# Exponentials after the next step's copies, factors and choices moved within the late steps, one-hots on VectorE, single scatters

**Profile.** The page is one execution under the profiler, slowest core; times in us unless marked ns, Lnnn a source line. Parts: engine busy times, 40 slices in busy tenths (PEclk is TensorE's granted clock), DMA queues, the critical chain, the costliest instruction groups (busy, mean ns, idle before and its releaser), DMA issues. The chain is left out here.

```text
span 1663.7 us, 31014 instructions
## 1 busy us (share of the span) xinstructions
PE 1512.2 (91%) x11103; PEld 1318.9 (79%) x11104; DVE 927.0 (56%) x1748; ACT 735.3 (44%) x1480; POOL 844.9 (51%) x985
## 2 busy tenths in 40 slices
PE   7898778999999999998954999999999979999986
PEld 5576767888888888877744988898999869999975
DVE  3756546777766776777765444533333654443361
ACT  2444445555555545555435444432332543343341
POOL 1444444655556556678732446552443656453242
PEclk9999989999999999999976999999999989999998
DMA  6111211221222112222112324342343433442121
GB/s 241 47 47 57 68 52 52 71 70 59 78 77 72 58 60 76 70 94 91 63 55 68 91 57 117 88 104 66 77 89 58 108 85 87 95 109 46 29 40 23
DMA packets 63596, 124.58 MB, mean 75 GB/s; under 512 B 13231, under 2 KB 13647, under 8 KB 62920
## 3 DMA queue, kind: packets, MB, share of 16 engines
q1 hardware_dynamic: 45184, 92.54, 16.8%
q0 software_dynamic: 17920, 29.31, 10.4%
q10 hardware_dynamic: 328, 0.50, 0.1%
HBM read 89.02 MB, written 46.27 MB: 81 GB/s over the span
## 5 line engine op out<-in xcount | busy, mean ns | idle before, releaser
L1361 PEld LDWEIGHTS hidden_ps<-gT,w 128*128 128x128 f32 x2880 | 349.8, 191 | 8.9 <-ACT hT L1280 4.0
L1361 PE MATMUL hidden_ps<-gT,w 128*128 128x256 f32 x2880 | 352.2, 284 | 5.0 <-ACT hT L1280 3.1
L1390 PE MATMUL expert_ps<-w,hT 128*128 128x512 f32 x1440 | 342.6, 398 | 8.1 <-DVE og L1330 8.1
L1390 PEld LDWEIGHTS expert_ps<-w,hT 128*128 128x128 f32 x1440 | 273.0, 191 | 66.1 <-DVE og L1330 8.5
L1305 DVE TENSOR_TENSOR hT<-gl,hT 128x512 fp32r<-128x512 f32 x160 | 130.5, 825 | 249.9 <-ACT hT L1280 244.0
L1165 POOL TENSOR_TENSOR w<-raw,w 128x1024 fp32r<-128x1024 f32 x64 | 155.1, 2435 | 200.2 <-ACT w L1159 199.5
L1278 ACT ACTIVATE gl<-hidden_ps 128x512 f32<-128x512 f32 x160 | 95.7, 598 | 333.9 <-PE hidden_ps L1361 185.1
L1262 POOL DMA_INDIRECT out_dram<-og,idx x80 | 130.3, 1629 | 154.5 <-DVE og L1330 140.9
L1330 DVE TENSOR_SCALAR og<-expert_ps,kept 128x512 f32<-128x512 f32 x80 | 59.1, 749 | 159.7 <-PE expert_ps L1390 156.4
L1288 ACT ACTIVATE gT<-yk 128x256 fp32r<-128x256 f32 x160 | 66.9, 418 | 109.1 <-DVE yk L1316 104.3
L1034 PE MATMUL main_ps<-wqkv_hi,zT 128*128 128x512 f32 x256 | 109.0, 441 | 4.8 <-DVE h L811 4.8
(11 more groups left out here) (179 smaller groups left out, 3214.0 us busy)
## 6 DMA issues: line engine op xcount, KB each, us to landing
raw<-L_ffn_moe_w_dram SPq DMA_DIRECT2D x64, 512.0 KB
normed_tokens<-h SPq DMA_DIRECT2D x128, 65.0 KB
xa<-x_dram SPq DMA_DIRECT2D x32, 256.0 KB, 2.7
xc<-x_dram SPq DMA_DIRECT2D x32, 256.0 KB, 3.0
attended_rows<-x SPq DMA_DIRECT2D x32, 256.0 KB, 2.0
fx<-attended_rows SPq DMA_DIRECT2D x128, 64.0 KB
out_dram<-fx SPq DMA_DIRECT2D x128, 64.0 KB
fx<-qkv_rows_dram SPq DMA_DIRECT2D x1, 1536.0 KB, 6.7
```

Of the source, the lines that this page charges most:

```text
L1361: last = pe.matmul(pH[:, q, f * W:(f + 1) * W], w1[p][l][:, k, cols], xT[g.s % 2][r][:, k, :], start=k == 0 and n == 0, stop=k == KT - 1 a ...
L1390: last = pe.matmul(pY[:, k, :], hT[par][l][:, f, k * P:(k + 1) * P], w2[p][r][:, f, :], start=f == 0 and n == 0, stop=f == FT - 1 and n == 2)
```

**Timings so far.**

| | before |
|---|---|
| median of 3 runs | 1667.84 us |
| profiled execution, its span | 1665.54 us, 1663.7 us |
| mean granted TensorE clock | 0.963 |
| TensorE busy | 1512.2 us (91%) |
| VectorE, ScalarE, GpSimd busy | 927.0, 735.3, 844.9 us |

**Computes.**

```python
x = x + xattn(layernorm(x), ctx)                 # 16 heads of 32, 77 keys, bias, output projection
h = layernorm(x)
h1 = h + attention(layernorm1(h)) @ proj         # over the 8 sequences, 16 heads, 4 key/value groups
y = layernorm2(h1)
top_p, top_i = top_k(softmax(y @ router), 2)     # shares made to sum to 1
order = argsort(expert of each choice, stable)   # place within the expert; places >= 1280 are dropped
fc1 = gelu(einsum('ech,ehf->ecf', xt, moe_w1))   # xt: rows gathered by expert
fc2 = einsum('ecf,efh->ech', fc1, moe_w2)
out = x + h1 + zeros.at[token].add(fc2 * share)
```

**Modification.**

- In steps up to FF, the exponentials of a step come after the next step's copies of transposed x and of transposed shares on ScalarE, and the copy of the attention output's high half comes before them. x's statistics and factors are made a step earlier.
- Steps after LATE make z's statistics (VectorE) and factors (GpSimd) near the head of the step; both factors come from one power. The gap's maximum and its exponential are moved within the step.
- The routing choice is made in three parts, at steps 46, 50 and 52, and its counting in the last steps; the first expert's weight pieces are loaded in other steps.
- The one-hots are all made by VectorE, from float16 operands, in a layout with the batch's eight tiles innermost.
- Gathers and scatters of the two blocks of a group have their own semaphores, and each block is scattered when it is ready.

```diff
-CHOICES = ((LATE, 0, 9), (LATE + 2, 9, 18), (LATE + 6, 18, 24), (LATE + 10, 24, 28), (STEPS - 2, 28, 31),
-           (STEPS, 31, 32))
+FIRST_PIECES = {LATE: (0,), LATE + 2: (1,), LATE + 4: (2,), LATE + 6: (3,), LATE + 8: (4,), LATE + 9: (5,),
+                LATE + 10: (6,), LATE + 11: (7,)}
+CHOICES = ((STEPS - 6, 0, 27), (STEPS - 2, 27, 31), (STEPS, 31, 32))
+COUNTS = {STEPS - 5: (0, 7, 1), STEPS - 4: (7, 15, 1), STEPS - 3: (15, 27, 1), STEPS - 1: (27, 31, 2)}
...
+            def factors(i):
+
+                f = tile(i, FF - 1)
+                if f is not None:
+                    pool.wait_ge(s["stat_f"], f + 1)
+                    var = mvf[:, f % 2, 1:2]
+                    pool.tensor_scalar(wf[:, 0:1], var, 1.0 + EPS, EPS * EPS, ALU.mult, ALU.add)
+                    link(pool, "pool_link", linked, pool.tensor_scalar(wf[:, 1:2], var, EPS, None, ALU.add))
+                    need(pool, s["h0_done"], f - 7)
+                    pool.tensor_tensor(rf[:, f % 8, :], wf[:, :], expo[:, :], ALU.pow).then_inc(s["rstd_f"], 1)
+                    pool.wait_ge(s["rstd_f"], f + 1)
+                    pool.tensor_scalar(shift[:, f % 8:f % 8 + 1], mvf[:, f % 2, 0:1], rf[:, f % 8, 1:2], -1.0,
+                                       ALU.mult, ALU.mult).then_inc(s["shift_f"], 1)
...
-                t = tile(i, 0)
-                if t is not None:
-                    pool.wait_ge(s["stat_x"], t + 1)
-                    need(pool, s["normed_x"], t - 1)
-                    link(pool, "pool_link", linked, power(rx[:, t % 2:t % 2 + 1], mvx[:, t % 2, 1:2], wx[:, :]))
-                    pool.tensor_scalar(shift_x[:, t % 2:t % 2 + 1], mvx[:, t % 2, 0:1], rx[:, t % 2:t % 2 + 1], -1.0,
-                                       ALU.mult, ALU.mult).then_inc(s["rstd_x"], 1)
+                if i > LATE:
+                    factors(i)
...
+                t = tile(i, -1)
+                if t is not None and t > 1:
+                    pool.wait_ge(s["stat_x"], t + 1)
+                    need(pool, s["normed_x"], t - 1)
+                    link(pool, "pool_link", linked, power(rx[:, t % 2:t % 2 + 1], mvx[:, t % 2, 1:2], wx[:, :]))
+                    pool.tensor_scalar(shift_x[:, t % 2:t % 2 + 1], mvx[:, t % 2, 0:1], rx[:, t % 2:t % 2 + 1], -1.0,
+                                       ALU.mult, ALU.mult).then_inc(s["rstd_x"], 1)
...
+                if i <= LATE:
+                    factors(i)
...
-                f = tile(i, FF - 1)
-                if f is not None:
-                    pool.wait_ge(s["stat_f"], f + 1)
-                    var = mvf[:, f % 2, 1:2]
-                    link(pool, "pool_link", linked,
-                         pool.tensor_scalar(wf[:, 0:1], var, 1.0 + EPS, EPS * EPS, ALU.mult, ALU.add))
-                    pool.tensor_tensor(rff[:, f % 2:f % 2 + 1], wf[:, 0:1], expo[:, 0:1], ALU.pow)\
-                        .then_inc(s["rstd_f"], 1)
-                    need(pool, s["h0_done"], f - 7)
-                    link(pool, "pool_link", linked, power(rf[:, f % 8:f % 8 + 1], var, wf[:, 1:2]))
-                    pool.tensor_scalar(shift[:, f % 8:f % 8 + 1], mvf[:, f % 2, 0:1], rf[:, f % 8:f % 8 + 1], -1.0,
-                                       ALU.mult, ALU.mult).then_inc(s["shift_f"], 1)
...
+            def exponentials(i):
+
+                t = tile(i, 2)
+                if t is not None:
+                    for half in range(2):
+                        act.wait_ge(s["shifted"], 2 * t + half + 1)
+                        shares = pr[:, t % 2, 2 * half:2 * half + 2, :, :]
+                        act.activation(shares, shares, ACT.Exp, scale=SCALE).then_inc(s["exp_done"], 1)
+
+            def high_halves(i):
+
+                t = tile(i, LP)
+                if t is not None:
+                    act.wait_ge(s["pv_mm"], t + 1)
+                    need(act, s["wo_mm"], t)
+                    act.activation(oT[0][:, :, :], parts(bank("pv", t)), ACT.Copy).then_inc(s["o_hi"], 1)
...
+                if 0 < i <= FF:
+                    exponentials(i - 1)
...
-                t = tile(i, 2)
-                if t is not None:
-                    for half in range(2):
-                        act.wait_ge(s["shifted"], 2 * t + half + 1)
-                        shares = pr[:, t % 2, 2 * half:2 * half + 2, :, :]
-                        act.activation(shares, shares, ACT.Exp, scale=SCALE).then_inc(s["exp_done"], 1)
+                if i < FF:
+                    high_halves(i)
+                if i >= FF:
+                    exponentials(i)
...
-                f = tile(i, FF + 5)
-                if f is not None:
-                    act.wait_ge(s["gap"], f + 1)
-                    need(act, s["weighed"], f - 1)
-                    act.activation(ex[:, f % 2:f % 2 + 1], gap[:, :], ACT.Exp).then_inc(s["gap_exp"], 1)
...
-                t = tile(i, LP)
-                if t is not None:
-                    act.wait_ge(s["pv_mm"], t + 1)
-                    need(act, s["wo_mm"], t)
-                    act.activation(oT[0][:, :, :], parts(bank("pv", t)), ACT.Copy).then_inc(s["o_hi"], 1)
+                if i >= FF:
+                    high_halves(i)
+                f = tile(i, FF + 5)
+                if f is not None:
+                    act.wait_ge(s["gap"], f + 1)
+                    need(act, s["weighed"], f - 1)
+                    act.activation(ex[:, f % 2:f % 2 + 1], gap[:, :], ACT.Exp).then_inc(s["gap_exp"], 1)
...
-                if 0 <= i - LATE - 1 < CH:
-                    weights["high"](act, 0, 0, i - LATE - 1)
-            act.wait_ge(s["found"], 1)
-            for b in range(2 * NT // BATCH):
-                k, part_no = divmod(b, NT // BATCH)
-                distance = choice["distance"][:, b % 2, :, :]
-                need(act, s["act_rows"], b - 1)
-                for n in range(BY_ACT):
-                    t = part_no * BATCH + n
-                    last = act.activation(distance[:, n, :], choice["ramp"], ACT.Abs, bias=choice["row"][:, k, t:t + 1],
-                                          scale=-1.0)
-                last.then_inc(s["dist"], 1)
-                act.wait_ge(s["dist"], b + 1)
-                need(act, s["tabled"], b - 1)
-                act.activation(choice["hot_row"][:, b % 2, 0:BY_ACT, :], distance, ACT.Relu,
-                               bias=choice["consts"][:, E + NT:E + NT + 1], scale=-1.0).then_inc(s["act_rows"], 1)
-
+                for j in FIRST_PIECES.get(i - 1, ()):
+                    weights["high"](act, 0, 0, j)
...
-                dve.tensor_copy(row, ri).then_inc(s["found"], 1)
-                dve.wait_ge(s["found"], 1)
+                chained(dve.tensor_copy(row, ri))
+                dve.tensor_copy(choice["row16"], ri)
                 chained(dve.tensor_tensor(block_start, within, row, ALU.subtract))
                 chained(dve.scalar_tensor_tensor(blk, block_start, 1.0 / P, base, ALU.mult, ALU.add))
...
-                row, blk, ramp = (choice[c] for c in ("row", "blk", "ramp"))
+                row, blk, ramps, number = (choice[c] for c in ("row16", "blk", "ramps", "number"))
                 for b in range(2 * NT // BATCH):
                     k, part_no = divmod(b, NT // BATCH)
                     tiles = slice(part_no * BATCH, (part_no + 1) * BATCH)
-                    rest_tiles = slice(part_no * BATCH + BY_ACT, (part_no + 1) * BATCH)
-                    shape = [P, BATCH, NBLK]
+                    shape, shape_rows = [P, NBLK, BATCH], [P, P, BATCH]
                     is_blk, hot_blk = choice["is_blk"][:, b % 2, :, :], choice["hot_blk"][:, b % 2, :, :]
                     need(dve, s["hots"], b - 1)
-                    dve.tensor_tensor(is_blk, bc(ramp[:, 0:NBLK], 1, shape), bc(blk[:, k, tiles], 2, shape),
+                    dve.tensor_tensor(is_blk, ramps[:, 0:NBLK, :], bc(blk[:, k, tiles], 1, shape),
                                       ALU.is_equal).then_inc(s["blks"], 1)
                     need(dve, s["tabled"], b - 1)
-                    shape_rows = [P, BATCH - BY_ACT, P]
-                    dve.tensor_tensor(choice["hot_row"][:, b % 2, BY_ACT:BATCH, :], bc(ramp, 1, shape_rows),
-                                      bc(row[:, k, rest_tiles], 2, shape_rows), ALU.is_equal)
+                    dve.tensor_tensor(choice["hot_row"][:, b % 2, :, :], ramps,
+                                      bc(row[:, k, tiles], 1, shape_rows), ALU.is_equal)
                     dve.wait_ge(s["blks"], b + 1)
-                    dve.tensor_tensor(hot_blk, is_blk, bc(number[:, tiles], 2, shape), ALU.mult).then_inc(s["hots"], 1)
+                    dve.tensor_tensor(hot_blk, is_blk, bc(number[:, tiles], 1, shape), ALU.mult).then_inc(s["hots"], 1)
...
+            def stats_f(i):
+
+                f = tile(i, FF - 1)
+                if f is not None:
+                    dve.wait_ge(fx_in[f % FX], 64 * (f // FX + 1))
+                    need(dve, s["shift_f"], f - 1)
```

(150 more changed lines are left out.)

5 lines of the change are left out of this document (2 added, 3 removed).

**Outcome.** The kernel now needs 1.7% less time.

The changed kernel takes 1639.51 us, the median of 4 runs (1637.49 to 1640.4), beside 1667.44 us for the kernel before in 4 runs: a ratio of 0.983 with an interval of 0.9813 to 0.9847, so about 28 us less. The profiled execution took 1637.49 us, the shortest of the four; its span is 1635.6 us, against 1663.7 us.

The account below looks back on a forecast made before the run. The prediction took TensorE to bound the kernel, 1512 of 1664 us busy, so only its waiting could return. Terms of 15 + 4 + 10 + 2 = 31 us off 1668 gave 1637 us, between 1623 and 1653.

Parts of the forecast that it names:

- The early steps: Cross-attention steps: copies no longer wait for exponentials, returning about two thirds of 11.7 and 11.5 us of TensorE's waits, 15 us.
- I expect that slack to suffice: Cross-attention steps: the exponentials, now a step nearer to their use, still come in time; no size of its own.
- The late steps: Late steps: z's factors and statistics earlier, routing choice later; 4 us of waits of 9.5 and 4.8 us return.
- The one-hots: Eight one-hot batches, all on VectorE: 16-bit operands at half the time make 2.7 us 1.3 us each; counted 10 us.
- The single scatters: Expert groups: last group's end one issue shorter, first transposes start on half of a gather; 2 us.
- The way to slower: Some 10 early steps wait 3 us more each after later exponentials, one-hots gain nothing: 1692 us; slower given 0.03.

**Why the prediction was right.**

It forecast 1637 us, between 1623 and 1653, and 1639.5 was measured. The total was right within 3 us. Of its four terms, those for the one-hots and the scatters came close. The early one had its mechanism right, but it priced waits that the new order does not touch, and more than half of the lead was lost again for other reasons. The late one was less than half of what it proved to be.

- **Main cause.** TensorE's work stayed at 1512 us and its waits fell. The three parts that carry the 28 us, each shown by undoing it alone in the changed kernel (1639.5 us): ScalarE's copies ahead of the exponentials (put back, 1648.6 us), z's statistics and factors at the head of the late steps (put back, 1650.5 us), and one-hots from operands that are all 16-bit (one operand kept in float32, 1648.6 us). They are worth 9, 11 and 9 us by the medians, and 11, 12 and 11 by the ratios to the kernel before.
- **The early steps, forecast at 15 us.** The forecast was that copies no longer behind the exponentials free the PSUM banks earlier and return two thirds of 23 us of waits for the low halves of x and of the attention output. The mechanism was right: up to the add of tile 8 these two waits fell from 15.8 to 6.9 us. In the later steps of that stage TensorE's wait for the low half of the attention output fell from 2.7 to 1.3 us a step, its granted clock rose from 0.91 to 1.00 (three steps took 32.7 us instead of 39.1), and VectorE's add of tile 8 came 15.5 us earlier, 13.9 of them by ScalarE's order alone (over the whole kernel the order is worth 9 us, by the medians). That 15.5 is close to 15 is in part luck. Of the 23 us, 8.2 lie behind tile 8, where the order is not changed, and grew to 11.8, while the clock and the other waits that went had no term. Only 6.9 us of the lead were left at tile 14.
- **"I expect that slack to suffice": this step failed in part, and what it overlooked beside it cost more.** The exponentials, now nearer to their use, were expected to come in time. At step 14 TensorE waited 4.0 us for z, the second block's normalised input, instead of 0.9, and 2.5 with ScalarE's old order put back, so 1.5 us are the exponentials' and 1.6 have another cause, which no run isolates. And with the factors merged into one power, GpSimd starts its products of the shares beside VectorE's z, which then takes 1.45 us instead of 0.54 in steps 15 to 18, just ahead of the low half of x that TensorE waits for. With GpSimd's products made to wait for z, z took 0.54 us again, the wait for the low half of x in these steps fell from 11.8 to the 8.2 us of before, and the kernel took 1632.4 us, 7 less. The forecast summed only what each engine waits for and took every operation's duration as fixed.
- **The late steps, forecast at 4 us: mis-sized, about 10.** From the cross-attention add of tile 28 (step 33) to the slot search it took 237.0 us before and 227.1 after, and 223.9 to 225.5 in three variants with the same late steps. The forecast took only part of two waits (9.5 and 4.8 us), which fell by 5.2, and held that the rest hangs on a chain that stays. z and its factors were in that chain: with them alone put back, the stretch took 236.8 us, and TensorE waited for z in nine steps for 7.9 us. A wait outside the forecast, for VectorE's transposed q, fell from 5.4 to 2.4 us. The regrouped choices are worth less, 2 to 5 us (spread nearly as before, 1641.8 us, with 232.0 us for the stretch).
- **The one-hots, forecast at 10 us: right.** The forecast was that eight batches of 2.7 us become 1.3 us each if VectorE takes 16-bit operands at half the time. A batch took 1.42 us, and the stretch 12.8 us instead of 22.2. With the row, block and number in float32 and all else as changed, 1024 elements took 1.22 us instead of 0.69, and the stretch 22.4 us. The Trainium skill, VectorE: DVE Perf Modes, "What auto-detection actually checks", says that the faster mode is taken when every tensor is 16-bit with unit step, and the two traces agree: one float32 operand is enough to lose it. Unseen was 1.1 us that the slot search lost ahead of it, 4.6 us instead of 3.5, to GpSimd's last weight piece and one more copy.
- **The single scatters, forecast at 2 us: about right in size.** Between the read of the table and the end lie 774.3 us before and 772.7 after. The six variants, whose expert stage is that of the changed kernel, took 771.0 to 773.3, so 1.6 us is little above what separates like runs, and the scatters were not undone alone. The chain that ends last holds two scatter issues of 1.56 and 1.55 us before and one of 1.55 after, which would be the whole of it; the gathers of half a group give nothing that the trace shows.
- **The way to slower did not come.** The fear was that the later exponentials push GpSimd's products past TensorE's next transposes and cost 3 us in each of some 10 early steps. TensorE waited for those products once, for 1.4 us.

So the total was near for a mixed reason: 8.6 us lost in steps 14 to 19 that were not foreseen (5.4 of them by the slow z; the other 3.2 stay without it, with TensorE's wait for z at step 14 still 2.8 us longer than before) stand against 6 us or more in the late steps that were not foreseen either.

**What to carry to other kernels.**

When a change reorders engine lists, follow one event through both traces, tile by tile: a gain of 15.5 us, a loss of 8.6 and a gain of 10 are seen that way and not in the total. Shortening or moving an idle engine's work changes what runs beside what: look at the durations of the operations next to it, not only at the waits. And if an operation is to run at the 16-bit pace, every operand must be 16-bit with unit step inside, which a batch laid innermost gives.

**What the runs showed of the hardware.**

- Waits of 2.7 us in each step went with a granted clock of 0.91 over three steps, waits of 1.3 us with 1.00: the same matmuls took 31.1 us and 28.7 us of TensorE's time.
- A float32 tensor_scalar of VectorE with its input and output in SBUF slows when GpSimd runs a tensor_tensor at the same time: 128x512 from 0.54 to 1.45 us, 128x64 from 0.20 to 1.15 us, 128x8 from 0.23 to 2.09 us beside subtractions of 2.35 us (z: beside the products of the shares). Moved apart, in two experiments, all three took their short time. The Trainium skill, GPSIMD Engine Reference, "Specifications", says that GpSimd shares its SBUF interfaces with VectorE and contends with those of its instructions that use two ports or read two tensors from SBUF; z takes 0.54 us for 128x512 where a float32 subtraction of that size takes 0.69, which fits an instruction at a faster pace, so the trace agrees as far as it goes; which ports z used no run shows.
- VectorE's tensor_tensor with a float16 result and all operands 16-bit: 640 elements in 0.49 us and 1024 in 0.69, against 0.82 and 1.22 us with one float32 operand.
- The granted clock of TensorE was not the same in the stretch from about 200 to 240 us (0.91 in the changed kernel's profile, 0.80 in three of the experiments with the same instructions there), and such a difference comes with about 4 us of time. What decides between them was not tried.
